# Second feed-forward product of a routed mixture of experts: high and low weights side by side in one 512-column product

**Profiler page.** The page is one execution under the profiler, slowest core; times in us unless marked ns, Lnnn a source line. Parts: engine busy times, 40 slices in busy tenths (PEclk is TensorE's granted clock), DMA queues, the critical chain, the costliest instruction groups (busy, mean ns, idle before and its releaser), DMA issues.

```text
span 1648.0 us, 49385 instructions
## 1 busy us (share of the span) xinstructions
PE 1503.6 (91%) x14183; PEld 1323.9 (80%) x14183; DVE 1202.8 (73%) x4194; ACT 863.7 (52%) x1776; POOL 919.2 (56%) x827
## 2 busy tenths in 40 slices
PE   1114999999999999999999999999999999999996
PEld 0003888888888888888888888888888888888885
DVE  6898887787777777778877877777777776433332
ACT  4444555555555555555555555555555555455552
POOL 5776455556556656555555565566565555433333
PEclk9999999999999999999999999999999999999999
DMA  7666566555656565665565565565565655533332
GB/s 229 192 192 172 96 106 108 109 105 115 113 114 109 111 106 112 112 110 113 104 109 110 105 115 113 114 108 112 100 118 112 110 97 107 90 54 54 54 54 26
DMA packets 350724, 180.98 MB, mean 110 GB/s; under 512 B 261840, under 2 KB 340112, under 8 KB 350352
## 3 DMA queue, kind: packets, MB, share of 16 engines
q1 hardware_dynamic: 299312, 107.66, 30.2%
q0 software_dynamic: 51168, 70.16, 25.8%
HBM read 35.96 MB, written 89.61 MB: 76 GB/s over the span
## 4 chain that ended last, share of the span: by engine, by line
PE 90%; DVE 7%; issue 1%; DMA 1%; POOL 0%; SPq 0%; POOLq 0%; ACT 0%; DVEq 0%
PE ps L885 43%; PE psy L984 43%; PE psa L885 3%; DVE xin L869 1%; DVE w_all L830 1%; DVE xs L569 0%; DMA b_bc<-in_L_ffn_b 0%; DVE rec L697 0%; DMA records<-rec,dest 0%; DVE rec L583 0%; DVE s_a L670 0%; DVE amax L861 0%; DVE rec L696 0%; DVE r_W L668 0%; PE pss L927 0%
## 5 line engine op out<-in xcount | busy, mean ns | idle before, releaser
L455 POOL DMA_INDIRECT out<-res,tok x270 | 474.4, 1757 | 591.3 <-DVE res L823 538.8
L516 ACT ACTIVATE h<-ps,b_col 128x256 f32<-128x256 f32 x1080 | 436.0, 473 | 583.7 <-PE ps L885 532.6
L885 PE MATMUL ps<-xt,w_all 128*128 128x256 f16 x6480 | 730.8, 273 | 0.9 <-issue 0.7
L984 PE MATMUL psy<-w_all,hidden 128*128 x6480 | 729.4, 273 | 1.1 <-DVE res L811 1.1
L885 PEld LDWEIGHTS ps<-xt,w_all 128*128 x6480 | 633.1, 98 | 78.3 <-issue 4.3
L984 PEld LDWEIGHTS psy<-w_all,hidden 128*128 128x128 f16 x6480 | 633.1, 98 | 75.3 <-issue 1.3
L841 DVE SCALAR_TENSOR_TENSOR hidden<-h,hidden 128x512 f16<-128x512 f32 x540 | 350.2, 689 | 278.2 <-ACT hidden L531 273.9
L531 ACT ACTIVATE hidden<-h 128x512 f16<-128x512 f32 x540 | 312.3, 637 | 0.0
L434 POOL DMA_INDIRECT records<-rec,dest x256 | 256.7, 1003 | 86.2 <-issue 80.1
L811 DVE SCALAR_TENSOR_TENSOR res<-psy,b_bc 128x512 f32<-128x512 f32 x135 | 93.3, 691 | 76.2 <-PE psy L984 71.0
L428 POOL TENSOR_TENSOR rstd<-var_eps,minus_half 128x1 f32<-128x1 f32 x128 | 87.4, 682 | 10.7
(11 more groups left out here) (118 smaller groups left out, 826.0 us busy)
## 6 DMA issues: line engine op xcount, KB each, us to landing
xin<-in_x SPq DMA_DIRECT2D x64, 256.0 KB
hidden<-in_L_ffn_W SPq DMA_DIRECT2D x32, 512.0 KB, 4.6
out<-xin SPq DMA_DIRECT2D x128, 128.0 KB
out<-res,tok POOLq DMA_INDIRECT x270
records<-rec,dest POOLq DMA_INDIRECT x256, 2.5
records<-pad_rec SPq DMA_DIRECT2D x18, 132.5 KB, 7.2
xt<-records SPq DMA_TRANSPOSE x135
meta<-records SPq DMA_DIRECT2D x135, 9.0 KB
```

The costliest lines, as they stand in the source:

```text
L455: pool.indirect_dma_start(out=out, out_offset=bass.IndirectOffsetOnAxis(ap=tok[:, st.slot(off, 8), h:h + 1], axis=0), in_=res[:, slot, h, ...
L516: act.activation(h32[:, q % 2, c % 2 * SLOTS:(c % 2 + 1) * SLOTS], ps1[q][:, c % 2 * SLOTS:(c % 2 + 1) * SLOTS], ACT.Gelu, bias=b1_col[:, ...
L885: ins = pe.matmul(psum, a, b, start=n == 0, stop=n == len(parts) - 1)
L984: ins = pe.matmul(psy[:, h, :], hidden[:, slot, k, c * SLOTS + h * P:c * SLOTS + (h + 1) * P], w, start=c == 0 and n == 0 and h == 0, stop ...
```

**Starting point.**

| | before |
|---|---|
| median of 3 runs | 1651.1 us (1650.68 to 1651.32) |
| the profiled execution's own time | 1649.76 us |
| its span in the trace | 1648.0 us |
| TensorE products busy | 1503.6 us (91%), 14183 instructions |
| weight loads busy | 1323.9 us (80%), 14183 instructions |
| DVE busy | 1202.8 us (73%), 4194 instructions |
| ScalarE busy | 863.7 us (52%) |
| GpSimd busy | 919.2 us (56%) |
| granted TensorE clock, mean | 0.998 |

**Reference program.**

```python
x = x + _L0_gnn_ref(_layernorm(x, axis=-1), adj, adj, L0_gnn_b)
x = x + _L0_ffn_ref(_layernorm(x, axis=-1), L0_ffn_Wr, L0_ffn_br, L0_ffn_W1, L0_ffn_b1, L0_ffn_W2, L0_ffn_b2)
...
E, K, CAPF = (8, 2, 1.25)
D, DFF = (256, 1024)
...
h = jax.nn.gelu(jnp.einsum('ecd,edf->ecf', expert_in, W1) + b1[:, None, :], approximate=False)
expert_out = (jnp.einsum('ecf,efd->ecd', h, W2) + b2[:, None, :]).reshape(E * cap, d)
contrib = expert_out[jnp.where(keep, slot, 0)]
y = jnp.zeros((N, d), xf.dtype).at[tok].add(contrib * w_norm[:, None])
```

**Patch.** The high and the low W2 of a chunk lie 2048 elements apart in w_all. One product now streams both, as 512 columns, against the high part of the hidden values, so that high x high lands in columns 0 to 255 of psy and high x low in columns 256 to 511; a second product of 256 columns adds low x high to the first half. psy grows from one PSUM bank to two, one for each half of the slots. A tile has 32 products of W2 for 48. DVE reads the first half with scale and bias, and a second instruction, which waits for the first, adds the scaled second half and frees psy.

```diff
-        psy = ctx.enter_context(nc.psum_tensor("psy", [P, 2, D], F32))
+        psy = ctx.enter_context(nc.psum_tensor("psy", [P, 2, 2 * D], F32))
...
+        y_half = sem("y_half")
...
                     dve.wait_ge(y_psum, st.val(off, plus=1))
-                    dve.scalar_tensor_tensor(res[:, slot], psy[:], 1 / (HS * WS),
+                    dve.scalar_tensor_tensor(res[:, slot], psy[:, :, 0:D], 1 / (HS * WS),
                                              b2_bc[:, bass.DynSlice(e, 1), :].broadcast_to([P, 2, D]),
+                                             ALU.mult, ALU.add).then_inc(y_half, 1)
+                    dve.wait_ge(y_half, st.val(off, plus=1))
+                    dve.scalar_tensor_tensor(res[:, slot], psy[:, :, D:2 * D], 1 / (HS * WS), res[:, slot],
                                              ALU.mult, ALU.add).then_inc(y_read, 1)
...
-                        wh, wl = (w_cols[:, bass.DynSlice(e_down * (4 * DC * DFF) + ((2 + k) * DC * DFF + c * D), D)]
-                                  for k in range(2))
-                        for n, (k, w) in enumerate(((0, wh), (1, wh), (0, wl))):
-                            for h in range(2):
-                                ins = pe.matmul(psy[:, h, :],
-                                                hidden[:, slot, k, c * SLOTS + h * P:c * SLOTS + (h + 1) * P], w,
-                                                start=c == 0 and n == 0 and h == 0, stop=c == FC - 1 and n == 2 and h == 1)
+                        whl = w_all[:, bass.DynSlice(e_down, 1), 2:4, c * D:(c + 1) * D].rearrange("p e k c -> p (e k) c")
+                        wh = w_cols[:, bass.DynSlice(e_down * (4 * DC * DFF) + (2 * DC * DFF + c * D), D)]
+                        for h in range(2):
+                            hh, hl = (hidden[:, slot, k, c * SLOTS + h * P:c * SLOTS + (h + 1) * P] for k in range(2))
+                            pe.matmul(psy[:, h, :], hh, whl, start=c == 0, stop=False)
+                            ins = pe.matmul(psy[:, h, 0:D], hl, wh, start=False, stop=c == FC - 1)
```

**Outcome.** The edit hardly moved the run time (-0.38%).

The changed kernel takes 1645.14 us (median of 7 runs, 1644.14 to 1645.39) against 1651.12 us of the kernel before (7 runs): 6.0 us less, a ratio of 0.9962 with a 95% interval of 0.995 to 0.9974. The profiled execution took 1644.14 us, its span is 1642.4 us, 5.6 less than that of before. One correction to the description ahead of the prediction: the step body is written to be unrolled 8 times, but this program has no loop; every step stands in it once.

What follows compares the result with a forecast made beforehand. The prediction took TensorE to set the pace, busy for all 200 us of the window. Saving 5.4 us on instructions and paying 1.5 us for the second DVE read gave -3.9 us: 1647.2 us, range 1641 to 1653.

Steps and rivals of the forecast that it cites:

- the 5.4 us: W2 products on TensorE: 16 fewer instructions a tile at 2.5 ns save 40 ns, over 135 tiles 5.4 us.
- The rival that the 2.5 ns go with the columns: W2 products: the extra time belongs to columns, so nothing is saved, 1652.6 us; no separate chance given.
- The rival that the weight load holds a 256-column product at 109.2 ns: W2 products: a 512-column one would save up to twice as much, near 1642 us; no separate chance given.
- DVE has room: DVE: a second sum of 0.69 us, 0.75 with the wait, raises its share from 79% to about 85%; it fits.
- no new wait in the steady part: TensorE's reuse of psy: DVE's read still ends early enough, so the steady part gets no added wait.
- The strongest way to the other side: Routing-heavy steps: longer DVE queue makes TensorE wait 0.5 us every fourth step, 17 us, 1664 us; slower overall given 0.09.
- the slack of 2.7 us: From the read that frees psy to TensorE's next use: 3.4 us before, 2.7 after the change.
- The price of the second read: DVE's second sum: 0.75 us added to the wait at the start and 0.75 behind the last product, 1.5 in all.
- The wait of 1.1 us: TensorE's one wait for a read of the sums, placed at the run's start, to grow by 0.75 us.
- The sum: Whole kernel: -5.4 us saved on products plus 1.5 us for the second DVE read gives -3.9 us.

**Why the prediction was right, and what it left out.**

**The main cause.** Every product of TensorE costs its columns plus about 2.5 ns, so the same 12,288 columns of a tile in 32 instructions for 48 take 40 ns less. With 135 tiles on an engine that is busy nearly all the time this saves 5.4 us. The time fell by 6.0 us (1651.12 to 1645.14 us, ratio 0.9962, interval 0.995 to 0.9974; 5.6 us between the spans of the two traces), because pauses of 1.4 us went as well and 1.3 us were paid at the end of the run; both are told below. The forecast was 1647.2 us with a range of 1641 to 1653; it had the 5.4 us (16 x 2.5 ns a tile) and the end of the run, and lacked the pauses. The trace has W2 blocks (the products of W2 of one tile) of 5.24 us before and 5.20 after. Taking only the wide product apart again, with the two PSUM banks and both DVE reads left in, brought the blocks back to 5.24 us and the kernel to 1653.46 us. The price holds at three widths: from one product's start to the next it is 215.8 ns at 512 columns, 109.2 at 256, and 55.8 at 128 (the last with each product of 256 columns split in two), where 2.4 GHz (granted clock 1.00 in this stretch) gives 213.3, 106.7 and 53.3. Every product here has a weight load of its own, so the runs show 2.5 ns for the pair; which of the two it belongs to was not tried.

The Trainium skill, "TensorE: Matmul & The Clock Gate", section "Wait — 56ns, not 53.3ns?", puts the distance of warm products at their columns over 2.4 GHz plus about 2.5 ns, a fixed cost of each. The distances of this case, 215.8, 109.2 and 55.8 ns, agree at all three widths.

**The rival that the 2.5 ns go with the columns** (no saving, 1652.6 us) is out: the columns did not change and the blocks shrank. **The rival that the weight load holds a 256-column product at 109.2 ns** (about 1642 us) is out too: then a wide and a narrow product would take 213.3 + 109.2 = 322.5 ns together, and they take 325. Products of 128 columns follow each other in 55.8 ns, though the trace shows each weight load as 98 ns long.

**DVE has room.** The prediction expected 85% busy and no new wait in the steady part. Measured: 170.31 of 200 us, and one wait of TensorE for a read of psy in the run, as before. The strongest way to the other side, 0.5 us in every fourth step and 1664 us, did not happen. But the slack of 2.7 us that was forecast came from one step. Over all blocks, from the end of the read to the next use of psy, the median is 3.44 us (4.17 before) and the smallest 0.28 us in the first such block and 0.84 behind it (1.37 and 2.12 before).

**The price of the second read.** Forecast 0.75 us at two places, 1.5 us. Measured: a distance of 0.72 us between the two reads, and 1.30 us more from the start of the last but one W2 block to the end of the run, in which the two last blocks' own saving of 0.08 us is contained. The size is right; one place was wrong. The wait of 1.1 us was put at the start of the run, but it stands at the last tile, whose W2 block follows the one before with no W1 block between (1.06 us at 1630.38 before, 1.79 after). A total for the run says nothing of where its one wait lies.

**The step that was missing.** The sum gave -3.9 us; the spans differ by 5.6 us and the medians by 6.0. Of the missing 1.7 us in the spans, 1.4 are pauses ahead of the next step's first product: eleven W2 blocks of the kernel before last 5.29 to 5.53 us, none of the changed kernel over 5.21. (The W1 blocks and small products were 0.2 us shorter, and the end of the run cost 0.1 less than forecast.) The rows that the prediction rested on held one regular step, and a mean over many blocks was not looked at. The cause is TensorE's sequencer, which reads two expert numbers into registers at the start of each step (1.35 us on average, with single loads of up to 907 ns for 300). It was about 18 products ahead of the array: 1.95 us with 256-column products, 2.90 us with the wide ones among them. Block by block, what the loads take, plus 0.27 us, less this cover, adds up to 1.40 us of pauses before, as measured, and to none after. That the cover is what counts was shown by two more register loads in each step: they cost the kernel before 127.9 us (1778.88 us) and the changed kernel 29.6 us (1674.7 us). The forecasts of these two runs, about 1700 and 1645 to 1648 us, had the mechanism but took the two more loads for 1.07 us instead of 1.27, and left out the 0.27 us from the last load to the product. With both, the sum over all blocks gives 125.8 us for the 127.1 us of pauses that the kernel before then had in its W2 blocks, and 26.4 for the 27.5 of the changed kernel.

What stays open: why single register loads take two or three times as long. In the kernel before, 13 of the 14 steps with a load over 600 ns are the same step of a group of four; no run tried what delays them. The 1.4 us are those of one traced execution; the two kernels in which a 512-column or a 256-column product was split had pauses of 2.9 and 3.4 us. The last 0.4 us between the difference of the spans and that of the medians is within the scatter of the runs (1650.68 to 1651.96 before, 1644.14 to 1645.39 after).

**What to carry to other kernels.**

Where TensorE is the engine that never waits, count its instructions beside its columns: each one that can be merged at equal columns gave back 2.5 ns here, 0.3% of the time in all. The added DVE read cost only what stood bare at the last two tiles (1.3 us), because in every other step DVE was done at least 0.28 us before TensorE wanted psy again. Register loads of TensorE's sequencer between blocks were free here only while they took at least 0.27 us less than the products already queued, and wider products lengthened that cover. Before a sum is closed, take the same distance for all blocks, not for one: regular blocks show the price, the irregular ones a second effect.

**What was unexpected of the hardware.**

- TensorE's sequencer led the array by about 18 products in these kernels, whatever their width: 1.95 us (256 columns), 2.90 us (512 and 256 in turn), 1.95 us (512, 128, 128).
- A load of one number from SBUF into a register of that sequencer took 294 to 310 ns in two cases of three, and up to 907 ns before and 996 ns after. With the register operations behind them, two loads cost on average 1.35 us of sequencer time, four 2.62 us.
- Weight loads that the trace shows as 98 ns long did not keep products of 128 columns from following each other in 55.8 ns: the starts of the loads were 56 ns apart, too.
